# Gates of the second mixture of experts read back by DMA, and a PSUM bank of its own for the chain behind them

### Which function is being tuned?

```python
h = _layernorm(x) * (1 + cb) + sb
x = x + gb * _L0_ffn_ref(h, ...)               # 64 experts, 44 + 2 tiles of 128 hidden rows
...
h = _layernorm(x) * (1 + ca) + sa
x = x + ga * _L1_attn_ref(h, ...)              # y, then y @ Wo: "second residual" of the change
h = _layernorm(x) * (1 + cb) + sb
x = x + gb * _L1_ffn_ref(h, ...)

def _L1_ffn_ref(x, router_w, router_b, w1, w2):      # E = 8, F = 512, D = 128
    probs = softmax(x @ router_w + router_b)          # 9 gates a token
    top_v, top_i = top_k(probs, 2)
    gates = sum(one_hot(top_i, E + 1) * top_v[..., None], -2)
    h = gelu(einsum('btd,edf->ebtf', x, w1))
    y = einsum('ebtf,efd->ebtd', h, w2)
    return einsum('bte,ebtd->btd', gates[..., :E], y) + gates[..., E:] * x
```

### What was edited?

The nine gates of a chunk are no longer cut into three bfloat16 parts. They are transposed once in float32, copied to one small buffer, stored to DRAM by SP (`store_gates`, at tile 40 of the first stage, and twice in the second), and read back by DMA, each expert's row broadcast to 128 partitions, into the four 512-column slots that held the gates of layer 0; the null gate gets a slot of its own. GELU now writes PSUM banks 2 and 3, and DVE multiplies that by the slot. The "b" chain gets PSUM bank 5 and the buffers `xb` and `hb`, and its jobs move from tiles 17 to 45 to tiles 8 to 31. The up half of the first stage keeps three banks in place of four; its last tile shares bank 3 with tile 1.

```diff
+        GB, UB, SIDE_B, ACC, SIDE = (0, 1), (2, 3, 4), 5, 6, 7
+        HB, GU1 = GB, (2, 3)
...
-            return UB[3 if j == HT - 1 else j % 3]
+            return UB[1 if j == HT - 1 else j % 3]
...
-            return g + 1 - (4 if j < 3 else 3)
+            return g + 1 - (2 if j in (1, HT - 1) else 4 if j in (0, 2) else 3)
...
+            def store_gates(m):
+                sp.wait_ge(g1_kept, m + 1)
+                sp.dma_start(cols(g1_dram, m), gt[0:E1, :]).then_inc(g1_out, 16)
+            def gates_of(c, e):
+                return g1_dram[e:e + 1, c * CHUNK:(c + 1) * CHUNK].broadcast_to([P, CHUNK])
...
+                    if n < RB_SLOTS:
+                        sp.wait_ge(gu_done, ROUTED_TILES * CHUNKS)
+                    else:
+                        sp.wait_ge(m_done, F1T * (n - RB_SLOTS + 1))
+                    sp.dma_start(rb[:, e % RB_SLOTS, :], gates_of(c, e)).then_inc(r1_in[e % RB_SLOTS], 16)
...
# PE: jobs of "b"                     # DVE: jobs of "b"
-                    if j == 17:      # y transposed
+                    if j == 8:
-                    if j == 19:      # times Wo
+                    if j == 10:
-                    if j == 21:      # DVE: second residual
+                    if j == 11:
-                    if j == 24:      # PE: transposes; DVE: statistics
+                    if j == 13:
-                    if j == 26:      # ACT: square root
+                    if j == 15:
-                    if j == 27:      # DVE: normalise
+                    if j == 16:
-                    if j == 31:      # PE: transposes back; ACT: modulation
+                    if j == 19:
-                    if j == 33:      # PE: router product
+                    if j == 21:
-                    if j == 34:      # DVE: router, then 36, 37, 40
+                    if j == 22:      # then 24, 25, 28
-                    if j == 45:      # PE: gates transposed; ACT: kept
+                    if j == 31:
...
-                s.done(v.tensor_copy(parts[:, :, 0, :], w0[:]))
-                s.done(v.tensor_tensor(w1[:], w0[:], parts[:, :, 0, :], ALU.subtract))
-                s.done(v.tensor_copy(parts[:, :, 1, :], w1[:]))
-                s.done(v.tensor_tensor(w0[:], w1[:], parts[:, :, 1, :], ALU.subtract))
-                s.done(v.tensor_copy(parts[:, :, 2, :], w0[:]))
...
-            def spread(c, e):
-                return pe.matmul(ps[:, NB if e == NE1 else RB[e % 2], :], T["sel1"][0:PARTS * E1, e, :],
-                                 g1[0:PARTS * E1, ds(c * CHUNK, CHUNK)], start=True, stop=True)
...
-                if j % F1T == 0 and (k > 0 or e >= 2):
-                    pe.wait_ge(m_done, g - F1T)
...
-                    a(gu[:, j % 2, :], ps[:, HB[j % 2], :], ACT.Gelu).then_inc(gelu_done, 1)
+                    a(ps[:, GU1[j % 2], :], ps[:, HB[j % 2], :], ACT.Gelu).then_inc(gelu_done, 1)
...
-                    v.tensor_tensor(hm[:, j % RING1, :], ps[:, RB[e % 2], :], gu[:, j % 2, :], ALU.mult).then_inc(m_done, 1)
+                    v.tensor_tensor(hm[:, j % RING1, :], ps[:, GU1[j % 2], :], rb[:, e % RB_SLOTS, :], ALU.mult).then_inc(m_done, 1)
```

More of the change, by code:

```diff
@@ L1004 @@
 TOP1 = 2
-EARLY_LOADS = ("wqkv", "wo", "wr", "b_r1", "sel1")
+EARLY_LOADS = ("wqkv", "wo", "wr", "b_r1")
 FFN0_LOADS = len(EARLY_LOADS) + 4
-ROUTER_STEPS = 20
+ROUTER_STEPS = 15
 WG, WU, WD = 0, HIDDEN_ALL, 2 * HIDDEN_ALL
@@ L1094, in experts @@
         null = weights_at(T, NULL_AT, CHUNK)
+        g1_dram = nc.dram_tensor("gates1_fm", [E1, TOK], F32, kind="Internal").ap()
         split = nc.dram_tensor("w_split", [HT, P, CHUNK], F32, kind="Internal").ap()
         xc = sb("e_x", [P, CHUNK])
-        hc = y_fm = sb("e_h", [P, CHUNK])
+        hc = sb("e_h", [P, CHUNK])
         nt = sb("e_nt", [P, CT, D])
@@ L1114, in experts @@
         top = sb("e_top", [P, CT, 8])
-        parts = sb("e_parts", [P, CT, PARTS, E1], BF16)
-        g1 = rw[:, 0, :]
+        gt, xb, hb, rb_null = (rw[:, 0, 2 * CHUNK * i:2 * CHUNK * (i + 1)].bitcast(F32) for i in range(4))
+        y_fm = hb
         rb = rw[:, 1, :].bitcast(F32).rearrange("p (s c) -> p s c", c=CHUNK)
-        GB, UB, ACC, SIDE = (0, 1), (2, 3, 4, 5), 6, 7
-        HB, RB, NB = GB, (4, 5), 2
-        side = ps[:, SIDE, :]
+        GB, UB, SIDE_B, ACC, SIDE = (0, 1), (2, 3, 4), 5, 6, 7
+        HB, GU1 = GB, (2, 3)
+        side, side_b = ps[:, SIDE, :], ps[:, SIDE_B, :]
         ln_a = LayerNorm(nc, ctx, "e_lna", T, xc, hc, nt, SIDE, 2)
-        ln_b = LayerNorm(nc, ctx, "e_lnb", T, xc, hc, nt, SIDE, 3)
+        ln_b = LayerNorm(nc, ctx, "e_lnb", T, xb, hb, nt, SIDE_B, 3)
         wh_done = sem("wh_done")
@@ L1159, in experts @@
         g1_kept = sem("g1_kept")
+        g1_out = sem("g1_out")
+        r1_in = [sem(f"r1_in{i}") for i in range(RB_SLOTS)]
+        rn_in = sem("rn_in")
         split_out = [sem(f"split_out{s}") for s in range(W_SLOTS)]
@@ L1166, in experts @@
         gelu_done = sem("gelu_done")
-        r1_done = sem("r1_done")
-        rn_done = sem("rn_done")
         nh_done = sem("nh_done")
@@ L1262, in load_rb, with store_rows @@
                         .then_inc(rb_in[s], 16)
+            def store_gates(m):
[3 more added lines that the diff above has]
+                return g1_dram[e:e + 1, c * CHUNK:(c + 1) * CHUNK].broadcast_to([P, CHUNK])
+            def store_rows(c):
+                sp.wait_ge(x_done, c + 1)
+                sp.dma_start(cols(out, c), cols(x_fm, c)).then_inc(stored, 16)
             for j in range(HT):
@@ L1276, in _ @@
                     load_rb(c, j)
+                    if j == 40 and c >= 2:
+                        store_gates(c - 2)
                 if c == 1:
@@ L1280, in _ @@
             for c in range(CHUNKS):
-                sp.wait_ge(x_done, c + 1)
-                sp.dma_start(cols(out, c), cols(x_fm, c)).then_inc(stored, 16)
+                if c in (2, 4):
+                    store_gates(CHUNKS - 2 if c == 2 else CHUNKS - 1)
+                sp.wait_ge(g1_out, 16 * (c + 1))
+                for e in range(NE1):
+                    n = NE1 * c + e
+                    if n < RB_SLOTS:
[3 more added lines that the diff above has]
+                    sp.dma_start(rb[:, e % RB_SLOTS, :], gates_of(c, e)).then_inc(r1_in[e % RB_SLOTS], 16)
+                    if e == 0:
+                        if c > 0:
+                            sp.wait_ge(nh_done, c)
+                        sp.dma_start(rb_null, gates_of(c, NE1)).then_inc(rn_in, 16)
+                    if e == RB_SLOTS and c > 0:
+                        store_rows(c - 1)
+            store_rows(CHUNKS - 1)
             sp.wait_ge(stored, 16 * CHUNKS)
@@ L1347, in jobs @@
                             pe.wait_ge(beta_done, m)
-                        if k > 2:
-                            pe.wait_ge(g1_kept, m - 1)
                         ln_a.pe_x(pe)
@@ L1356, in jobs @@
                     m = c - 2
-                    if j == 17:
-                        if f["a"]:
-                            pe.wait_ge(beta_done, c)
-                        else:
+                    if j == 8:
+                        if k > 2:
                             pe.wait_ge(g1_kept, m)
@@ L1364, in jobs @@
                         for t in range(CT):
-                            mm = pe.transpose(side[:, t * P:(t + 1) * P], y_tm[:, t, :], T["ident"][:])
+                            mm = pe.transpose(side_b[:, t * P:(t + 1) * P], y_tm[:, t, :], T["ident"][:])
                         mm.then_inc(yt_done, 1)
-                    if j == 19:
+                    if j == 10:
                         pe.wait_ge(yfm_done, m + 1)
-                        pe.matmul(side, wo[:], y_fm[:], start=True, stop=True).then_inc(wo_done, 1)
-                    if j == 24:
+                        pe.matmul(side_b, wo[:], y_fm[:], start=True, stop=True).then_inc(wo_done, 1)
+                    if j == 13:
                         pe.wait_ge(xb_done, m + 1)
                         ln_b.pe_x(pe)
-                    if j == 31:
+                    if j == 19:
                         ln_b.pe_n(pe, m)
-                    if j == 33:
+                    if j == 21:
                         pe.wait_ge(ln_b.h, m + 1)
@@ L1378, in jobs @@
                         for t in range(CT):
-                            mm = pe.matmul(side[:, t * E1:(t + 1) * E1], hc[:, t * P:(t + 1) * P], wr[:], start=True, stop=True)
+                            mm = pe.matmul(side_b[:, t * E1:(t + 1) * E1], hb[:, t * P:(t + 1) * P], wr[:], start=True, stop=True)
                         mm.then_inc(lg1_done, 1)
-                    if j == 45:
+                    if j == 31:
                         pe.wait_ge(cut, m + 1)
                         for t in range(CT):
-                            mm = pe.matmul(side[0:PARTS * E1, t * P:(t + 1) * P], parts[:, t, :, :].rearrange("p i e -> p (i e)"),
-                                           T["ident_bf"][:], start=True, stop=True)
```

(66 more changed lines are left out.)

### What does the profiler show before the change?

One profiled execution on the slowest core, in us unless ns is written; L12 is line 12 of the kernel. 1 busy time (PEld: TensorE's weight loads), 2 busy tenths in 40 slices (PEclk: granted clock), 3 DMA queues, 4 the chain that ended last, 5 costly groups with the idle time before them and its releaser, 6 DMA issues. The chain is left out here.

```text
span 1947.0 us, 25663 instructions
## 1 busy us (share of the span) xinstructions
PE 1717.3 (88%) x7284; PEld 1047.1 (54%) x7284; DVE 1414.6 (73%) x2678; ACT 803.1 (41%) x1493; POOL 675.3 (35%) x610
## 2 busy tenths in 40 slices
PE   2788899761999989989899898998989999999999
PEld 1455555351665656556466564665654455555555
DVE  5788776367775887988979979799798587444444
ACT  1477666531333324334243343433424443533333
POOL 2011111100000782846829558386374374000000
PEclk9999988855999999999999999999998999999999
DMA  7544444011777787666576666665750000000000
GB/s 267 159 137 113 136 111 113 3 63 39 223 223 214 205 274 204 183 189 198 164 205 194 174 204 175 195 197 172 205 163 1 6 0 6 6 6 6 6 5 5
DMA packets 157485, 250.65 MB, mean 129 GB/s; under 512 B 22005, under 2 KB 60238, under 8 KB 154185
## 3 DMA queue, kind: packets, MB, share of 16 engines
q1 hardware_dynamic: 153751, 247.43, 43.0%
q10 hardware_dynamic: 1586, 1.30, 0.2%
q0 software_dynamic: 2048, 0.79, 0.2%
HBM read 214.97 MB, written 34.47 MB: 128 GB/s over the span
## 5 line engine op out<-in xcount | busy, mean ns | idle before, releaser
L1290 PE MATMUL psum<-e_hhi,e_ring 128*128 128x512 f32 x704 | 438.7, 623 | 35.8 <-ACT e_gu L1542 10.8
L1542 ACT ACTIVATE e_gu<-psum 128x512 f32<-128x512 f32 (+1 forms) x368 | 219.0, 597 | 589.4 <-DVE e_hm L1728 310.5
L1299 PE MATMUL psum<-e_hm,w_d 128*128 128x512 f32 (+1 forms) x736 | 387.6, 609 | 29.3 <-DVE e_hm L1728 20.5
L1793 POOL TENSOR_TENSOR e_prod<-e_state,e_phi 128x512 f32<-128x512 f32 x256 | 353.6, 1417 | 13.9 <-DVE e_y L1599 7.2
L1725 DVE TENSOR_TENSOR psum<-psum,rw 128x512 f32<-128x512 f32 x352 | 243.8, 693 | 126.4 <-PE psum L1292 102.6
L1761 DVE TENSOR_TENSOR e_hm<-psum,e_gu 128x512 f32<-128x512 f32 x256 | 175.2, 689 | 203.5 <-ACT e_gu L1567 151.8
L1291 PE MATMUL psum<-e_hhi,e_ring 128*128 128x512 f32 x704 | 282.1, 401 | 0.0
L1292 PE MATMUL psum<-e_hlo,e_ring 128*128 128x512 f32 x704 | 281.7, 400 | 0.0
L1567 ACT ACTIVATE e_gu<-psum 128x512 f32<-128x512 f32 x256 | 152.4, 597 | 279.1 <-PE psum L1292 264.9
L1406 PE MATMUL psum<-e_hm,w_gu 128*128 128x512 f32 x512 | 264.0, 601 | 3.2 <-DVE w_d L1743 2.6
L1728 DVE TENSOR_TENSOR e_hm<-psum,e_gu 128x512 f32<-128x512 f32 x352 | 243.5, 692 | 31.9 <-issue 4.9
(11 more groups left out here) (230 smaller groups left out, 2245.8 us busy)
## 6 DMA issues: line engine op xcount, KB each, us to landing
e_ring<-w_split SPq DMA_DIRECT2D x308, 256.0 KB, 4.1
rw<-rw_fm SPq DMA_DIRECT2D x192, 176.0 KB
qk_parts<-at_part SPq DMA_DIRECT2D x96, 192.0 KB, 2.8
w_split<-e_ring SPq DMA_DIRECT2D x44, 256.0 KB, 3.3
rw<-rw_fm SPq DMA_DIRECT2D x64, 160.0 KB
at_qs<-qk_parts SPq DMA_DIRECT2D x16, 576.0 KB
at_ks<-qk_parts SPq DMA_DIRECT2D x16, 576.0 KB
rw<-rw_fm SPq DMA_DIRECT2D x64, 144.0 KB
```

Source lines behind the costliest of these rows:

```text
L1290: pe.matmul(out, w_hi, x_hi, start=first, stop=False)
L1299: mm = pe.matmul(ps[:, ACC, :], weights_at(T, WD + P * j, P)[0:rows(j), :], hm[0:rows(j), slot(j), :], start=(j == 0), stop=(j == HT - 1))
L1542: a(act_g[0:r, j % 2, :], ps[0:r, GB[j % 2], :], ACT.Silu).then_inc(silu_done, 1)
L1793: ins = tt(out[:, at], x[:, at], y[:, at], op)
```

### What were the times without the change?

| | |
|---|---|
| time, median of 3 runs | 1950.46 us (1947.92 to 1954.22) |
| the profiled execution: time, span | 1948.77 us, 1947.0 us |
| PE busy over the span | 1717.3 us (88%) |
| DVE busy | 1414.6 us (73%) |
| ACT busy | 803.1 us (41%) |
| POOL busy | 675.3 us (35%) |
| spreading products, L1394 | 72, from 1472.4 to 1935.0 us, median 384 ns each |
| stretch 1600 to 1900 us (second stage) | PE busy 291.68 us, DVE 153.81, ACT 112.18 |

### What happened to the run time?

Change in run time: -2.4%.

The changed kernel took 1902.75 us (1902.04 to 1907.9, 4 runs) beside 1952.28 us of the kernel before in the same comparison (1947.92 to 1954.22): ratio 0.9759, 95% interval 0.9741 to 0.9776. That is 49.5 us less, where the forecast was 25 us less, with a range that ended at 1909 us.

The account below looks back on a forecast made before the run. TensorE was taken to set the pace in the second stage, with TensorE and VectorE both tight in the first. From 1950.5 us, 30 us of spreads less and 5 us of new waiting more gave 1925 us, between 1909 and 1940.

Parts of the forecast that it names:

- the time of the spreading products: Second stage, TensorE: each spread costs about 0.51 us of the path, 4.2 us a chunk, about 30 us gained over seven chunks.
- the first of the eight chunks: Second stage's first chunk: VectorE is busy 45.7 of 50 us splitting weights, so no gain was counted.
- GELU into PSUM and the broadcast reads: Second stage: the reads have at least twelve tiles of lead and stay off the path; GELU into PSUM has slack.
- VectorE's five cutting steps: First stage: five steps of 0.20 us leave VectorE, 1 us a chunk, of which little is on the path.
- 5 us of new waiting: First stage: the moved jobs have less lead, costing 0.8 us of new waiting a chunk, about 5 us in all.
- the waits that it named: First stage: y's and the normalisation's transposes two tiles behind VectorE, square root on a busy ScalarE tile, router among VectorE's sums.
- The three up banks for four: First stage: should cost nothing, since the shared tiles are light on VectorE.
- The rival that the forecast named: TensorE stands still at tiles 8, 13, 19 for 5 us or more, clock drops; near 1958 us; chance of slower 0.04.

### Why the forecast missed

The kernel became 49.5 us faster, forecast were 25 us. Two causes make up the gain, both shown by putting them back alone. The "first stage" is measured here from the first chunk's last write of the layer-0 residual to the last chunk's, the "second stage" from there to the last write of the result, each in one profiled execution.

The main cause is the time of the spreading products (nine a chunk, each copying a row of gates to all partitions) on TensorE. With the 72 products put back into the changed kernel, written to a bank that nobody reads, it took 1934.5 us instead of 1902.75, and the second stage 467.6 us instead of 434.3 (466.7 in the kernel before). The forecast read this rightly from the chain of waits: 2.07 us instead of 1.56 at a tile with a spread, 4.2 us a chunk over seven chunks, 30 us; measured 32.4, of which 30.0 lie in those seven chunks. (32 tiles at 1.56 us are 49.9 us and not 49.8; that changes nothing.) The forecast counted nothing for the first of the eight chunks; it took 69.1 us from the last residual write to its result, 71.5 before. That GELU into PSUM and the broadcast reads stay off the path held: VectorE's waits show no read of the gates, and with the products back the second stage was as long as before.

The second cause is the time of VectorE's five cutting steps, which cut the gates into three bfloat16 parts, in the first stage, and here the forecast failed. It took them for five steps of 0.20 us, 1 us a chunk, of which little is on the path, and put them into its sum at nothing. Both halves were wrong. The size was read from the second stage, where GpSimd was idle at that moment. In the first stage, where six of the eight chunks run them, the first two steps took 0.97 and 0.99 us, each ending about with one of GpSimd's products of 1.03 us, and all five 2.5 us a chunk. And the time was on the path: VectorE's multiplication for the mixture comes behind the steps, TensorE's down product waited for it 0.8 to 2.8 us in each of the six chunks of the kernel before, and in five of these chunks the granted clock of the next 5 us was 0.50 to 0.72 (1.00 in the first of them). With only four of the steps taken out of the kernel before, it took 1939.2 us (ratio 0.9956, 0.9938 to 0.9974), and its first stage was 8.3 us shorter. With all five put back into the changed kernel it took 1929.7 us instead of 1902.75. With the moved jobs at their old tiles as well, it took 1921.1 us with the five steps and 1898.1 without: 23.0 us, where the forecast had nothing, and 19.8 us in the first stage (879.9 and 860.1). The Trainium skill states a rule that bears on the length of the steps, in "SBUF — State Buffer", section "Who interferes with whom": a VectorE operation with two SBUF inputs, or a cast in a two-port mode, and a GpSimd operation that reads SBUF exclude each other through a shared port pair. With that rule the trace agrees: a cast takes 968 ns and a subtraction 986 ns beside the products, 186 and 196 ns behind them. No run here took GpSimd's products away; what shows the hold-up is the same operation beside them and behind them in every one of the six chunks.

The forecast also counted 5 us of new waiting, 0.8 us a chunk, from the jobs moved from tiles 17 to 45 to tiles 8 to 31. Two of the waits that it named came, and larger than that: TensorE's waits of the changed kernel in four chunks of the first stage are

```profile
PE psum L1392 <- DVE e_y L1610: 9.6, 4, 2.6
PE psum L1411 <- DVEq L1645: 6.3, 4, 1.6
PE psum L1321 <- DMA e_ring<-w_split: 4.3, 6, 1.3
PE psum L1330 <- DVE e_hm L1732: 3.2, 6, 0.7
```

that is 2.4 us a chunk for VectorE's last sum of the attention's output y, and 1.6 us for the router's result. But other waits shrank beside them; in the same chunks of the kernel before, TensorE waited:

```profile
PE psum L1299 <- DVE e_hm L1728: 10.4, 10, 2.8
PE psum L1290 <- DMA e_ring<-w_split: 7.2, 6, 2.3
PE psum L1290 <- ACT e_gu L1542: 6.4, 4, 1.9
```

All the waits listed for TensorE in these four chunks sum to 31.8 us in either kernel. The wait for VectorE's multiplication (L1728 before, L1732 after) fell from 10.4 to 3.2 us; with the steps taken out at the old tiles it fell from 10.3 to 4.4. That is the steps' part. For the others a likely reason, not tested, is that VectorE works off its arrears while TensorE waits for a job. With the jobs put back to tiles 17 to 45 the kernel took 1898.1 us and the first stage 860.1 us instead of 863.6. So the earlier tiles cost 4.7 us by the medians and 3.5 us by the profiles, which is the size of the 5 us forecast, but not clear of the scatter. The three up banks for four cost nothing that can be seen, as forecast: with the jobs at the old tiles and the cutting steps back, the first stage took 879.9 us with the chain's own bank and buffers and 876.2 us in the kernel before, so these bring nothing either.

The rival that the forecast named was that TensorE stops for 5 us a chunk at the moved jobs and runs at a lower clock behind it, which ends in a slower kernel. In the changed kernel TensorE waited 2.4 us a chunk at tile 8, and 0.2 us each at tiles 13 and 19; the kernel was not slower. What the forecast did not see is that the kernel before already had such stops, at its cutting steps, so the change took stops and low clock away. With the cutting steps put back at the new tiles, TensorE stood still 5.04 us for the router and then ran 5.5 us at a granted clock of 0.50; the first stage took 887.2 us, 11 us more than in the kernel before.

In sum, by the two profiled executions, which differ by 45.9 us: second stage 32.4 us gained (forecast 30), first stage 12.6 us gained (forecast 5 lost). By medians of runs: the products put back cost 31.7 us (forecast 30), the steps 23.0 us (forecast 0), the earlier tiles 4.7 us (forecast 5, measured not clear of the scatter). 31.7 + 23.0 - 4.7 is 50.0 us, beside the 49.5 measured (the medians of the kernel before lie up to 2.3 us apart from one comparison to another). So nearly all of the 24 us by which the forecast missed is the term of the cutting steps. What stays open is how the steps' cost splits between the wait and the clock that falls behind it. With and without the steps at the old tiles, 9.2 of 13.1 us in four chunks were busy time of TensorE at a lower granted clock (0.96 to 0.99 against 0.99 to 1.00), and between the two kernels compared it was 7.6 of 7.7 us, but no run held the clock fixed.

### What carries over to other kernels?

Take the duration of a small operation from the stage in which it will run, not from one where its neighbours idle: the same cast took 0.19 us in one stage and 0.97 us in the other. Where two engines are both nearly full, size what you take off the second one as carefully as what you take off the first: here 2.6 us of VectorE's time a chunk were worth 3.3 us of the chunk. Ask which operation of the other engine comes right behind the work you remove, and look at the granted clock after that wait. A product that only copies a row to all partitions can be replaced by a broadcast read from DRAM when it can be asked for several tiles ahead; here such a read of 256 KB landed 3.2 us after its issue (median of 72) and cost no wait.

### What did the runs show of the hardware?

- A cast or subtraction of VectorE on 36 elements a partition in SBUF took 0.18 to 0.20 us with no product of GpSimd running, and 0.96 to 0.99 us while GpSimd ran 512-column products of 1.03 us between SBUF tiles; it ended about when the product did. Reductions of 1024 elements kept their 1.21 us beside them.
- A product of 27 rows and 512 columns in bfloat16, of median 384 ns, pushed the next tile back by 0.51 us between float32 matmuls.
- After 5.04 us of standstill the granted clock of TensorE was 0.50 for 5.5 us, and 0.98 in the next 5.5. In the kernel before, after 5 us in which TensorE was busy 1.42 us, with single waits of 1.70 and 1.89 us, it was 0.50 for 5 us.
- Removing 2.6 us of VectorE work a chunk shortened the chunk by 3.3 us; of that 2.3 us were shorter busy time of TensorE, at a granted clock of 0.99 to 1.00 instead of 0.96 to 0.99.
